# Masks in the first stage, transposed means behind image 1, and MRA products between an image's two products

**Profiler page.** One profiled execution on the slowest core, in us unless ns is written; L12 is line 12 of the kernel. 1 busy time (PEld: TensorE's weight loads), 2 busy tenths in 40 slices (PEclk: granted clock), 3 DMA queues, 4 the chain that ended last, 5 costly groups with the idle time before them and its releaser, 6 DMA issues. The chain is left out here.

```text
span 2624.8 us, 53552 instructions
## 1 busy us (share of the span) xinstructions
PE 2387.4 (91%) x16482; PEld 2069.7 (79%) x16482; DVE 1724.2 (66%) x3852; ACT 1181.7 (45%) x1789; POOL 1312.7 (50%) x1195
## 2 busy tenths in 40 slices
PE   7858889899779999999999999999994999999945
PEld 2325239677569999999999999999994999999934
DVE  4457568566656776676676667667753888888833
ACT  2314587677523333333333333333332666666613
POOL 3433466477524544644555464455432666766620
PEclk9979899999979999999999999999996999999966
DMA  9847666122260000000000000000002555555458
GB/s 220 190 105 144 138 184 245 57 72 72 68 251 11 18 17 10 18 18 11 16 18 16 11 18 18 10 13 14 10 10 67 172 161 164 173 166 166 131 206 306
DMA packets 95989, 243.74 MB, mean 93 GB/s; under 512 B 22489, under 2 KB 37437, under 8 KB 95296
## 3 DMA queue, kind: packets, MB, share of 16 engines
q1 hardware_dynamic: 67904, 177.68, 23.5%
q10 hardware_dynamic: 10752, 33.04, 4.3%
q0 software_dynamic: 17280, 32.32, 3.4%
HBM read 147.49 MB, written 95.42 MB: 93 GB/s over the span
## 5 line engine op out<-in xcount | busy, mean ns | idle before, releaser
L923 ACT ACTIVATE pt<-ps 128x512 f32<-128x512 f32 x512 | 299.7, 597 | 484.5 <-PE ps L1002 470.2
L1265 PE MATMUL ps<-va,pt 128*128 128x129 f32 x4096 | 498.0, 274 | 0.0
L2079 POOL DMA_INDIRECT slots_x<-xg,sslot x248 | 246.1, 993 | 498.6 <-DVE sslot L1841 377.0
L1265 PEld LDWEIGHTS ps<-va,pt 128*128 128x128 f32 x4096 | 480.7, 191 | 3.5
L2105 POOL DMA_INDIRECT y_tok<-ye,ids x284 | 284.1, 1000 | 188.5 <-DVE ye L1920 93.0
L1777 DVE TENSOR_REDUCE nmax<-ps 128x1 f32<-128x1024 f32 x256 | 305.4, 1213 | 12.1 <-PE ps L1276 11.8
L1000 PE MATMUL ps<-qt,xt 128*128 128x256 f32 x1024 | 295.8, 289 | 1.5 <-DVE qt L1849 1.4
L1002 PE MATMUL ps<-qt,xt 128*128 128x256 f32 x1024 | 288.6, 282 | 0.0
L1001 PE MATMUL ps<-qt,xt 128*128 128x256 f32 x1024 | 288.5, 282 | 0.0
L974 ACT ACTIVATE hm<-ps,wr 128x512 f32<-128x512 f32 x284 | 193.6, 689 | 167.3 <-PE ps L1002 166.9
L1376 PE MATMUL ps<-w_sb,hm 128*128 128x128 f32 x2272 | 265.1, 275 | 0.0
(11 more groups left out here) (372 smaller groups left out, 5144.6 us busy)
## 6 DMA issues: line engine op xcount, KB each, us to landing
wr<-in_w_rows SPq DMA_DIRECT2D x71, 578.0 KB
slots_x<-blank SPq DMA_DIRECT2D x108, 216.0 KB, 2.0
xe<-slots_x SPq DMA_DIRECT2D x71, 288.0 KB
xin<-in_x SPq DMA_DIRECT2D x32, 512.0 KB, 3.3
y_tok<-zeros SPq DMA_DIRECT2D x64, 256.0 KB, 2.0
hm<-y_tok SPq DMA_DIRECT2D x32, 512.0 KB, 4.9
out<-ot ACTq DMA_DIRECT2D x32, 512.0 KB, 4.7
xc<-in_x SPq DMA_DIRECT2D x32, 256.0 KB, 8.1
```

What stands on the lines that cost most here:

```text
L923: nc.scalar.activation(pt[:, qq % 2, 2 * kp:2 * kp + 2, :], ps[:, 4 + kp % 2, :].rearrange("p (k n) -> p k n", k=2), ACT.Exp).then_inc(exp ...
L1265: ins = mm(ps[:, 6 + q % 2, 0:C + 1], pt[:, q // 2 % 2, k, q % 2 * P:(q % 2 + 1) * P], va[:, k, :], start=(k == 0), stop=(k == TILES - 1))
L2079: g.indirect_dma_start(slots_x, bass.IndirectOffsetOnAxis(sslot[:, k:k + 1], 0), rows_of(b)[:, k, :], None, bounds_check=SLOTS - 1, oob_is ...
```

**Old kernel.**

| | us |
|---|---|
| time, median of 3 runs (2625.44 to 2628.13) | 2627.24 |
| the profiled execution: time | 2626.89 |
| the profiled execution: span | 2624.8 |
| busy in the span: TensorE | 2387.4 (91%) |
| VectorE | 1724.2 (66%) |
| GpSimd | 1312.7 (50%) |
| ScalarE | 1181.7 (45%) |

**Reference program.**

```python
x1, x2, x3, x4 = jnp.split(x, 4, axis=1)
xa1 = x1 * jax.nn.sigmoid(conv(jax.nn.relu(bn(conv(x1, pa_w1))), pa_w2))
xa2 = jax.nn.relu(bn(conv(x2, la_w, padding=(1, 1))))
xm = blurpool(maxpool3(x3))                       # 11 x 11 means
xh1 = conv(xm, mra_h1, padding=ph, groups=DS)     # "MRA": four depthwise convolutions
...
gate = jax.nn.sigmoid(bn(xh1 + xw1 + xh2 + xw2))
xa3 = x3 * gate[:, :, ri][:, :, :, ci]
x4p, idx1 = maxpool2x2(x4)                        # idx1: which of four corners, kept as masks
xg = ga12(x4p, ...)                               # pools again, two depthwise convolutions, attention map
xa4 = maxunpool2x2(bn(xg), idx1)
x_att = jnp.concatenate([xa1, xa2, xa3, xa4], axis=1)
x = x + conv(jax.nn.relu(bn(conv(x_att, mlp_w1))), mlp_w2)
...
t = t + attention(layer_norm(t))                  # t: tokens of x
t = t + experts(layer_norm(t))
```

**Patch.** The masks of x4 are made in the first stage, right after each chunk is pooled, in the same buffer, and stored from there; the second load of the chunks is gone, and a chunk's load waits for the store of the one before. The last step of x3's maxima goes ahead of the wait for its image's eviction. The means are transposed after image 1 instead of before it, with the two warming products dropped; ScalarE copies them instead of VectorE, and the MRA products of eight channel sets run between `hidden_image` and `conv2` of images 2 to 9 instead of behind images 1 to 8. The product with the second statistics of x4's branch (`OF_Z`) moves from image 13 to image 12, ScalarE's square roots from image 16 to 14. x1 is loaded in pieces of one and four images. At the start of attention the first statistics on VectorE and the first normalisation on GpSimd go ahead of the preparation of the weights.

```diff
-ROOTS_AT = 16
+ROOTS_AT = 14
...
@@ loads, first stage
             for n in range(1, BG):
+                if n in (2, 4, 6):
+                    sp.wait_ge(mask_st, 64 * (n // 2))
+                    load_chunk(96, 0, n // 2)
                 if n <= 6:
                     sp.wait_ge(x1t_full, 2 * n)
                     load_stacked(n + 1)
                 sp.wait_ge(x3_free, n)
                 load_x3(n)
-                if n in (1, 3, 5):
-                    sp.wait_ge(xc_free, (n + 1) // 2)
-                    load_chunk(96, 0, (n + 1) // 2)
-                if n == 6:
-                    load_x1(0)
+                load_x1(n - 1, 1)
+                if n % 2:
+                    sp.wait_ge(mask_ready, n // 2 + 1)
+                    store_masks(n // 2)
+            load_x1(7, 1)
...
             sp.wait_ge(x1t_full, QUADS)
-            sp.wait_ge(xc_free, 4)
+            sp.wait_ge(mask_st, 64 * 4)
             for n in range(DS // MRA_CH):
                 if n >= 2:
                     sp.wait_ge(taps_free, n - 1)
                 sp.dma_start(taps[:, n % 2, :], d["mra"][n, :, :]).then_inc(taps_ld[n % 2], 16)
-                if n in (1, 3, 5):
-                    load_x1((n + 1) // 2)
+                if n < 6:
+                    load_x1(BG + 4 * n, 4)
...
             sp.wait_ge(taps_free, DS // MRA_CH)
-            for n in range(2):
-                load_chunk(96, n % 2, n)
             sp.wait_ge(zero_set, 1)
-            for n in range(2):
-                sp.wait_ge(mask_ready, n + 1)
-                store_masks(n)
-            sp.wait_ge(mask_st, 64 * 2)
-            for n in range(2, 4):
-                load_chunk(96, n % 2, n)
-            for n in range(2, 4):
-                sp.wait_ge(mask_ready, n + 1)
-                store_masks(n)
...
@@ ScalarE, image loop
                 gate1(b - 1, (b - 1) % 2)
+                if b == 1:
+                    act.wait_ge(mra_full, 1)
+                    copy(xmt.rearrange("p (g b c) -> p b g c", g=G, c=DS), ps[0:XM * XM, 6:8, :].rearrange("p k (q g c) -> p (k q) g c", q=4, g=G)).then_inc(mra_ready, 1)
...
@@ TensorE, image loop
-            pe.wait_ge(xm_ready, 1)
-            pe.wait_ge(la_evac, 4 + B)
-            for b in range(BG):
-                ins = nc.tensor.transpose(ps[0:XM * XM, 6 + b // 4, b % 4 * P:(b % 4 + 1) * P],
-                                          xm[:, :].rearrange("p (s b) -> p b s", b=BG)[:, b, :], ident)
-            ins.then_inc(mra_full, 1)
-
-
-            for n in range(WARM):
-                mm(bank(2)[:, 0:3 * P], ident, consts[:, 0:3 * P], start=True, stop=True)
-            pe.wait_ge(mra_ready, 1)
             def next_image(b, p):
 
                 pe.wait_ge(pb_relu, b)
                 hidden_image(b)
+                if 2 <= b < 2 + DS // MRA_CH:
+                    mra_channels(b - 2)
                 pe.wait_ge(pg_sig, b)
                 conv2(b - 1, p)
 
             def mra_channels(n):
 
+                if n == 0:
+                    pe.wait_ge(mra_ready, 1)
                 pe.wait_ge(taps_ld[n % 2], 16 * (n // 2 + 1))
...
+            def means():
+
+                pe.wait_ge(xm_ready, 1)
+                pe.wait_ge(la_evac, 4 + B)
+                for b in range(BG):
+                    ins = nc.tensor.transpose(ps[0:XM * XM, 6 + b // 4, b % 4 * P:(b % 4 + 1) * P],
+                                              xm[:, :].rearrange("p (s b) -> p b s", b=BG)[:, b, :], ident)
+                ins.then_inc(mra_full, 1)
+
             for b in range(1, B):
                 if b == BG:
-                    pe.wait_ge(x1_ld[1], 16 * (G - 1))
+                    pe.wait_ge(x1_ld[1], 16 * 6)
                 next_image(b, (b - 1) % 2)
-                if b <= DS // MRA_CH:
-                    mra_channels(b - 1)
+                if b == 1:
+                    means()
...
                     pe.wait_ge(own_moments, OF_MR)
                     mm(ps[:, 5, 0:2 * BG], mean32, st8[:, 0:2, :].rearrange("p k c -> p (k c)"), start=True, stop=True).then_inc(all_moments, 1)
+                    pe.wait_ge(own_moments, OF_Z)
+                    mm(ps[:, 4, 0:2], mean4, st[:, 1, 0:2], start=True, stop=True).then_inc(all_moments, 1)
                 elif b == 11:
                     pe.wait_ge(attn_ready, 1)
                     mm(bank(4), gm[:, 4 * P:5 * P], a2[:, :], start=True, stop=True).then_inc(p2_full, 1)
-                elif b == 13:
-                    pe.wait_ge(own_moments, OF_Z)
-                    mm(ps[:, 4, 0:2], mean4, st[:, 1, 0:2], start=True, stop=True).then_inc(all_moments, 1)
...
@@ VectorE: mask(n) moves ahead of the first stage
-            dve.wait_ge(mra_full, 1)
-            v.tensor_copy(xmt.rearrange("p (g b c) -> p b g c", g=G, c=DS), ps[0:XM * XM, 6:8, :].rearrange("p k (q g c) -> p (k q) g c", q=4, g=G)).then_inc(mra_ready, 1)
...
             def mask(n):
 
-                dve.wait_ge(xc_ld[n % 2], 64 * (n // 2 + (1 if n % 2 else 5)))
-                c = quads(xc[:, n % 2, :], 2 * HP, HP)
+                c = quads(xc[:, 0, :], 2 * HP, HP)
                 top = x4p[:, n * N512:(n + 1) * N512].rearrange("p (a w) -> p a w", a=2 * HP)
...
+            for n in range(BG):
+                pv = p3[:, n % 2, :].rearrange("p (y x) -> p y x", x=W + 2)
+                inner = pv[:, :, 1:W + 1]
+                for k in range(4):
+                    b = n * 4 + k
+                    if k == 3:
+                        triples3(inner, W, cols)
+                        link(v.tensor_copy(pv[:, :, 0:1], pv[:, :, 2:3]))
+                        v.tensor_copy(pv[:, :, W + 1:W + 2], pv[:, :, W - 1:W]).then_inc(p3_ready, 1)
+                    dve.wait_ge(la_evac, b + 5)
+                    v.bn_stats(bn_la[:, b * 6:b * 6 + 6], ps[0:64, 4 + k, :]).then_inc(la_stat, 1)
+
...
+                    if k == 0 and n % 2 == 0:
+                        pooled4(n // 2)
+                        mask(n // 2)
...
-            mask(0)
...
-            mask(1)
...
-            mask(2)
-            mask(3)
...
@@ VectorE, start of attention
             dve.wait_ge(k_free, 1 + B)
+            ln_stats(0, bn1, mv1, ln1_ready)
             link(v.memset(ones[:, :], 1.0))
...
-            ln_stats(0, bn1, mv1, ln1_ready)
             all_turns(dve, turn, link, 72)
...
@@ GpSimd, start of attention
             link(g.memset(xn3[:, :, 0:1], 1.0))
+            pool.wait_ge(ln1_ready, 1)
+            normalise(xn3, 1, 0, mv1, rs1, xn_ready)
             g.memset(xg[:, :, C + 1:ROW], 0.0)
             g.memset(xg_last[:, :, C + 1:ROW], 0.0)
             link(g.iota(number_i[:, :], pattern=[[1, TILES]], base=0, channel_multiplier=TILES))
             link(g.tensor_copy(number[:, :], number_i[:, :]))
-            pool.wait_ge(ln1_ready, 1)
-            normalise(xn3, 1, 0, mv1, rs1, xn_ready)
```

More of the change, by code:

```diff
@@ L586, in store_masks, with load_x1 @@
                     sp.dma_start(res[3 * DS:4 * DS, b0 * HW:(b0 + 2) * HW],
[L587 to L591, removed]
+                                 xc[DS * g:DS * (g + 1), 0, :]).then_inc(mask_st, 16)
+            def load_x1(b, n):
+                sp.dma_start(res[0:DS, b * HW:(b + n) * HW].rearrange("c (b n) -> c b n", b=n),
+                             x[b:b + n, 0:DS, :].rearrange("b c n -> c b n")).then_inc(x1_ld[b // BG > 0], 16)
             def load_x3(n):
@@ L658, in _ @@
             sp.dma_start(gates_d.rearrange("j n c s -> (j n) (c s)"), mr[:, :]).then_inc(part_ld, 16)
-            sp.wait_ge(mask_st, 64 * 4)
             sp.wait_ge(part_ld, GATES_OUT)
@@ L786, in _ @@
                         tile_copies1(QUAD_AT[n, k])
-                    if n == 7 and k == 1:
+                    if n == 7 and k == 2:
                         root(0)
@@ L1045, in _ @@
                         tiles1(QUAD_AT[n, k])
-                    if (n, k) == (6, 1):
+                    if (n, k) == (6, 2):
                         pe.wait_ge(w_ld, W_ALL)
@@ L1050, in _ @@
                         mm(ps[:, 3, 256:257], pa1[:, :], gram1[:, C:C + 1], start=True, stop=True).then_inc(m1_full, 1)
-                    if (n, k) == (6, 3):
+                    if (n, k) == (7, 0):
                         pe.wait_ge(gram1_ready, 3)
@@ L1068, in _ @@
             pe.wait_ge(h_ready, 1)
-            pe.wait_ge(x1_ld[0], 16)
+            pe.wait_ge(x1_ld[0], 16 * BG)
             hidden_image(0)
@@ L1479, in pooled4, with mask @@
                 dve.wait_ge(xc_free, n + 1)
+            def mask(n):
+                c = quads(xc[:, 0, :], 2 * HP, HP)
+                top = x4p[:, n * N512:(n + 1) * N512].rearrange("p (a w) -> p a w", a=2 * HP)
+                seen = tmp[:, 0, :].rearrange("p (a w) -> p a w", a=2 * HP)
+                link(tt(c[0], c[0], top, ALU.is_equal))
+                link(tt(c[1], c[1], top, ALU.is_equal))
+                link(tt(c[2], c[2], top, ALU.is_equal))
+                link(tt(c[1], c[1], c[0], ALU.is_gt))
```

(41 more changed lines are left out.)

**Outcome.**

| | before | after |
|---|---|---|
| time, median of 5 runs each, us | 2625.44 | 2612.87 |
| lowest to highest | 2620.54 to 2628.13 | 2609.71 to 2618.08 |
| span of the profiled execution | 2624.8 | 2610.8 |

What follows compares the result with a forecast made beforehand. The prediction took the first stage to be held by its loads, with bubbles in the image loop and at attention's start. It summed 8 - 12 - 10 - 6.7 = -20.7 us, from 2627.24 to 2606.5 us, between 2589 and 2620.

Steps and rivals of the forecast that it cites:

- 8 us for the mask stores in the first stage: First stage: mask stores of 4.2 MB take 20 us of transfers, some vanishing in the emptier last third; 8 us charged.
- VectorE has room for the masks: First stage: VectorE works about 30 of each 65 us, so eight mask operations per chunk fit there.
- 12 us from the bubble at the loop's start: Image loop's start: maxima no longer behind the last image's statistics, image 1's products ahead of the transposes; 12 us less.
- 10 us from the bubble at image 13: Image 13: TensorE waits for a moment VectorE computes after mask 0; with masks gone from that queue, 10 us less.
- MRA products between an image's two products, nothing: Image loop: placing the MRA products between an image's two products moves work on the same TensorE; no change in time.
- 6.7 us at the start of attention: Start of attention: moving the first statistics ahead of the weight preparation gives 6.7 us, on the path.

**Why the prediction came out 6 us too low.**

The main cause of the measured outcome: the image loop and the start of attention gave back about 30 us, and a longer first stage took 15.5 us of it, 13.4 of them through a new wait in its loading queue. The first stage's end moved from 178.03 to 193.50 us; with the x1 loads put ahead of the wait for the mask store, and nothing else altered, it was at 180.08 and the kernel took 2600.93 us instead of 2612.87. That the forecast was only 6 us off is in part luck: the first stage and the start of the loop came out 13.1 us worse than forecast, and the rest of the loop 7.1 us better.

- **The step that failed: 8 us for the mask stores in the first stage, charged as bytes on busy DMA engines.** The stage became 15.5 us longer, and most of that was not bytes. The DMA share of the first two thirds was 0.99 and 0.75 (0.97 and 0.81 before). What was overlooked stands in the diff: the chunk load now waits for the mask store, and the x1 loads stand behind it in the same queue. TensorE's waits for x1 tiles rose from 10.5 to 38.7 us. Exchanging the two loads brought 13.4 of the 15.5 us back with every byte still moved; cutting the stores to a sixteenth of their bytes, which also shortened the waits for them, brought 15.7; the 2.3 us between the two are less than the 3.0 us by which two traces of an unchanged first stage differ. The Trainium skill, in "DMA: Bandwidth & Descriptors", section "Issuing engines are not separate DMA queues", says that DMAs from any engine end on the same 16 DMA engines, so that issuing from several saves only issue time. In this trace the issuing queue also stood still for up to 7.4 us until a store had landed, and the loads behind that wait went out late. Issuing the stores from another queue was not tried.
- **VectorE has room for the masks: held.** With all mask work in the first stage and the stores cut to a sixteenth, the stage ended at 177.80 us, as before (178.03). It did make VectorE late at points: the last product of the first statistics waited 10.1 us for it instead of 4.4.
- **12 us from the bubble at the loop's start: right in kind, half in size.** From the end of the first stage to the ReLU of image 1 it took 11.7 us instead of 18.1, 6.4 less. The forecast had VectorE finish the last maxima earlier; relative to the stage it did not (GpSimd's last blur began 3.1 us behind the stage's end, 2.3 before), and two waits on VectorE grew: ScalarE's for the scale to 4.1 us from none, TensorE's for x2's moments to 4.7 us from 1.0. It was image 1 ahead of the transposes that saved: with the transposes of the means put ahead of image 1 again the kernel took 2622.34 us, ratio to the kernel before 0.9987 instead of 0.995, and TensorE waited 4.46 us for the means.
- **10 us from the bubble at image 13: it came, 11.6 by the trace** (15.7 us between the ReLUs of images 13 and 14, now 4.1), and 3.9 us more came in the images behind. The reason given, mask 0 ahead of the moments on VectorE, was the bubble's cause but not enough for the gain: with mask 0 alone moved behind the moments in the kernel before, the bubble went too, yet the kernel took 2625.11 us beside 2625.38. ScalarE then waited 4.3 us for x4's values at the loop's end. In that one trace the loop ended 4.6 us earlier, hardly more than the 4.4 us by which it differs between two traces of the unchanged loop.
- **MRA products between an image's two products, nothing: held.** With them behind the second product again the kernel took 2614.55 us, ratio 0.9951 against 0.995. One thing was not foreseen: in three images of the kernel before, all 32 MRA products ran beside `conv2` or right behind it, 3.5 to 3.7 us for both; in the changed kernel all but three of them or all run by themselves, 4.8 or 5.2 us for both, and with the order put back at best 4.3 us. What made the difference stays open; the order alone was not it. Nor was it foreseen that TensorE's waits for the tap matrices fell from 9.6 to 1.3 us, in the stretch from image 1 to image 13 that became only 1.6 us shorter: the transposes (2.1 us) now stand there too, and products were slower (the `conv2` that follows image 1's first product took 3.62 us, 1.90 before).
- **6.7 us at the start of attention: held.** The statistics start 6.6 us earlier behind the last copy, TensorE's first transposes 6.4 us earlier; with that part alone changed in the kernel before, it took 2618.85 us beside 2627.0, ratio 0.997 (0.9957 to 0.9984).

In sum, by the two traces: +15.5 to the end of the first stage, -6.4 to image 1, -1.6 from there to image 13, -11.6 and -3.9 to the end of the loop, -6.4 in attention, -14.4 together, beside -14.0 between the spans.

**What to carry to other kernels.**

A store that is moved into an earlier stage can cost more through what stands behind its wait than through its bytes, as here: look in the issuing queue at what the wait holds up, and put the loads that a busy engine needs next ahead of it. A bubble with a clear cause can be removed and still pay nothing, if the same work then delays the next hand-over; here the gain came only with all the masks out of the loop. And order the engine that is about to wait so that ready work goes first.

**What the runs showed of the hardware.**

A wait cost TensorE more than its length. With the transposes of the means put ahead of image 1, TensorE idled 4.46 us for the means, and the way from the end of the first stage grew by 8.6 us up to the ReLU of image 3 and by 10.6 up to the loop's end. The granted clock was 0.50 from 198 to 207 us, as in the changed kernel, but 0.58 from 207 to 225, though TensorE was busy in all 18 of those microseconds, and image 2's first product took 3.78 us instead of 1.98. In the changed kernel the clock was at 0.91 in the same 18 us. A clock of 0.50 is the level of 1.2 GHz, and 0.58 and 0.91 are mixtures with that of 2.4 GHz. In windows of 4 us the changed kernel is at 0.50 up to 210 us and at 0.99 behind, busy without a break from 200.96 us on; with the transposes first it is at 0.50 up to 222 us and at 0.98 behind, busy from 204.35 us on. Why the second slow stretch is so much longer these runs do not show. The Trainium skill, "TensorE: Matmul & The Clock Gate", Part 1, puts it as "the default state is throttled, and activity releases the throttle"; the windows agree that the clock was low behind the waits and rose with TensorE at work. The kernel before ran two extra products at this place (L1084), and its image 1 had its first product in 2.11 us; the change drops them, and the same product takes 3.78 us. What those two products are worth alone was not tried.

Products that write different groups of 32 partitions ran beside each other to a changing extent: `conv2` and 32 MRA products took 3.5 to 3.7 us together in three images of the kernel before, 4.8 us in five of the changed kernel, where three of the 32 overlapped, and 4.3 to 4.5 us in three with the MRA products put behind `conv2` again. The first two MRA sets write the same 32 partitions as `conv2`; none of their products overlapped with it in any of these three kernels, and the two took 5.1 to 5.2 us. The Trainium skill, "TensorEngine Tiling (Array Packing)", section "Tiling Modes", says that different tiles can run in parallel; the rows agree that they can, and show that they often do not. What decides how many overlap was not found.
